# Expert weights spread by a lane shuffle instead of a matmul, with weights laid out by part and a reordered start, in a two-layer transformer kernel

## The chip, the cores and the metric

The kernel runs on the 8 cores of one Trainium2 chip. Each core computes one of the 8 batch entries by itself, with the same weights; nothing is exchanged between cores. The metric is the device time of one execution in microseconds, taken on the slowest core. TensorE does the matmuls and writes them to PSUM, VectorE, ScalarE and GpSimd do the elementwise work, and SyncE and ScalarE issue the transfers.

## The reference

The input has 8 entries of 256 tokens x 256 features. There are two layers, and each is an attention step and a feed-forward step with adaptive layer norm (shift, scale and gate come from a product of a condition vector with a 256 x 1536 matrix). The step around which the change turns is the mixture of experts of the first layer:

```python
E, MOE_D, K = 16, 176, 6
scores = softmax(h @ gate_w.T)                # 256 tokens x 16 experts
topk_w, topk_idx = top_k(scores, K)
cw = zeros((T, E)).at[arange(T)[:, None], topk_idx].add(topk_w)
for e in range(E):
    g = h @ w_gate[e].T                       # 256 x 176
    u = h @ w_up[e].T
    out = silu(g) * u @ w_down[e].T           # 256 x 256
    y = y + cw[:, e:e + 1] * out
```

The second layer has a differential attention and a dense feed-forward network of inner width 1024, `silu(gate) * up @ w_down.T`.

## The kernel before

The 16 x 176 = 2816 inner rows of all experts lie one after another and are cut into 22 tiles of 128 rows, whatever expert a row belongs to; the dense network of the second layer adds 8 such tiles, numbers 22 to 29. Every tile is computed for all 256 tokens, with the inner rows on the partitions. Since the matmul's fast format (fp32r) is not exact, weights and activations are split into a high and a low part and each product is made of three: high x high, high x low, low x high. One tile is

- 12 up products (`mlp_tensor_up`, L822): gate and up, two halves of the features, three terms;
- a Silu on ScalarE (L875), its product with the up half on VectorE (L894, act);
- for experts, the weighting: the spreading product (`mlp_tensor_weights`, L852) multiplies the 0/1 matrix `which` (expert x inner row) with the expert weights of the tokens (`cw_rows`), so that each inner row holds the weight of its expert for each token; VectorE multiplies this into act (L899, weighted), into the same PSUM bank, 3 or 4 by turns;
- the high part on ScalarE (L888), the low part on VectorE (L907);
- 6 down products (`mlp_tensor_down`, L863), two halves of the tokens by three terms, summed in two PSUM banks over all tiles.

`mlp_tensor` runs up three tiles ahead of down and the spreading product two ahead. The order on each engine is that of its instructions in the program; semaphores join the engines. The weights of a tile are loaded by SyncE (`weights_load`, L746, 384 KB) into `RAW_SLOTS` raw buffers, and split into `W_SLOTS` = 8 pairs of high (L754 on ScalarE, L756 on GpSimd) and low parts (L762 on GpSimd). The first six tiles are split by GpSimd alone during attention 0 (the early splits).

The router (`router_vector`, L996 to L1028) computes the softmax and the top 6 on VectorE, tokens on partitions, and writes the kept weights as a high and a low part (L1026, L1028) into `cw`; TensorE turns them (L981), ScalarE copies them to `cw_rows` (L993).

The 0/1 matrix is loaded as bytes into the space of `o` (L1598, 88 KB), and GpSimd widens it (L1750) after its third early split. `o` is written by attention 0's output scaling (L709), which waits for that. The scaling stands on VectorE behind the four gate steps (`gate_vector`, L198 to L206), which make the gate that GpSimd then multiplies into `wo` (`gate_weights`, L495). The last step, L206, reads two SBUF tensors.

At the start SyncE issues in this order: the condition (cond), the shift and the scale columns of the modulation matrix (L1588, L1589), the attention weights, the rest of the modulation matrix, wo and small tables, then the raw tiles. ScalarE issues x and the constants. TensorE runs 14 warm matmuls (`keep_clock`, L107), the shift columns (L153), 2 warm matmuls, the scale columns (L153), the transposes of the normalised x (L265), 2 warm matmuls, and the projection (L308) on h, which ScalarE (L272) and VectorE (L279) make from the transposes and the columns. VectorE first clears both unused halves of `k_pad` (L1775), then computes the norm's statistics. Layer 1's modulation and attention weights are loaded in ten pieces between the expert tiles (`BESIDE`, L1606 to L1614).

## Time and profile before

| | before |
|---|---|
| three runs | 188.40, 188.83, 189.12 us; median 188.83 |
| profiled execution | 189.47 us; span of its slowest core (4) 187.4 us, others 185.5 to 187.2 |
| granted clock, by core | 0.997 to 1.000 |
| busy in the span | TensorE 173.5 us (93%), VectorE 119.7, ScalarE 106.5, GpSimd 93.6 |
| chain that ended last, by engine | TensorE 71%, VectorE 10%, ScalarE 7%, issue 5%, DMA 5% |
| chain, by line | L822 22%, L863 10%, L1174 5%, wmod transfer 4%, L153 3%, L107 3% |

The stages on core 4: start to 11.4 us, attention 0 to 46.8, norm and router to 51.8, experts to 103.7, attention 1 to 163, dense network to 184, output to the end. An instruction's time is that between its start and its end in the trace; those of one engine overlap at their ends, so the distance from start to start is what one costs in a row of several. Busy shares are averages over stages with different limits; which wait ends last in a stage tells what bounds it.

### The profile page before, as it was taken

To read this page: it belongs to the slowest core of one execution; us is meant where nothing else is said; L and a number is where in the kernel's file an instruction comes from. 1 tells how busy PE (TensorE), PEld (TensorE's weight loads), DVE (VectorE), ACT (ScalarE), POOL (GpSimd) and SP (SyncE) were. 2 spreads that over 40 slices of the span, in tenths; PEclk is the share of its full clock that TensorE was granted. 3 is DMA by queue.
4 is the path that set the end of the run, shared out by engine and by line. 5 is a ranking of instruction groups with operands and counts; after the bars stand their busy time and mean duration, and the time that the engine had idled before them with its cause. 6 is when DMAs were issued, how large, how long until landed. Compare 5 with 4: busy or idle time off the path is not lost.

```text
span 187.4 us, 3902 instructions; the slowest of 8 cores (185.5 to 187.4 us)
## 1 busy us (share of the span) xinstructions
PE 173.5 (93%) x1376; PEld 137.9 (74%) x1381; DVE 119.7 (64%) x308; ACT 106.5 (57%) x232; POOL 93.6 (50%) x97
## 2 busy tenths in 40 slices
PE   7898999879899999999999999798999888999992
PEld 2455896546599999999998887665565555789982
DVE  5528896774767666555555789698663566645543
ACT  4327968674358666666666329915667873154340
POOL 8821599981008888888885046482365730000000
PEclk9999999999999999999999999999999999999999
DMA  4999444350001799999997100000000000000001
GB/s 97 242 302 296 172 122 131 87 169 1 0 0 41 183 268 244 245 256 263 227 299 230 57 0 0 3 0 2 1 7 1 4 2 0 3 0 0 3 0 56
DMA packets 9458, 18.82 MB, mean 100 GB/s; under 512 B 1440, under 2 KB 4288, under 8 KB 9440
## 3 DMA queue, kind: packets, MB, share of 16 engines
q1 hardware_dynamic: 9152, 18.24, 34.4%
q10 hardware_dynamic: 288, 0.34, 0.7%
q8 instruction: 11, 0.18, 0.4%
q14 instruction: 7, 0.06, 0.1%
HBM read 18.28 MB, written 0.26 MB: 99 GB/s over the span
## 4 chain that ended last, share of the span: by engine, by line
PE 71%; DVE 10%; ACT 7%; issue 5%; DMA 5%; SPq 1%; POOL 1%; DVEq 0%; ACTq 0%; POOLq 0%
PE ps L822 22%; PE ps L863 10%; PE ps L1174 5%; DMA wmod<-in_wmod 4%; PE ps L153 3%; PE ps L107 3%; PE ps L308 3%; PE ps L1163 2%; PE ps L608 2%; PE ps L549 2%; PE ps L1124 2%; PE ps L595 2%; PE ps L1207 2%; PE ps L434 2%; PE ps L852 1%
## 5 line engine op out<-in xcount | busy, mean ns | idle before, releaser
L762 POOL TENSOR_TENSOR w_lo<-w_raw,w_hi 128x768 fp32r<-128x768 f32 x30 | 55.4, 1853 | 32.0 <-ACT w_hi L754 23.7
L822 PE MATMUL ps<-q_rows,w_hi 128*128 128x256 f32 x240 | 44.5, 284 | 0.0
L822 PEld LDWEIGHTS ps<-q_rows,w_hi 128*128 128x128 f32 x240 | 37.4, 192 | 0.4 <-issue 0.4
L822 PE MATMUL ps<-q_rows,w_lo 128*128 128x256 f32 x120 | 33.7, 283 | 0.0
L863 PE MATMUL ps<-w_hi,q_rows 128*128 128x256 f32 x120 | 26.2, 285 | 0.5 <-DVE q_rows L907 0.5
L754 ACT ACTIVATE w_hi<-w_raw 128x768 fp32r<-128x768 f32 x24 | 20.1, 845 | 9.3 <-PE ps L863 8.8
L822 PEld LDWEIGHTS ps<-q_rows,w_lo 128*128 128x128 f32 x120 | 23.0, 192 | 0.0
L863 PEld LDWEIGHTS ps<-w_hi,q_rows 128*128 128x128 f32 x120 | 20.7, 191 | 0.9 <-DVE q_rows L907 0.9
L899 DVE TENSOR_TENSOR ps<-probs,ps 128x256 f32<-128x256 f32 x22 | 9.4, 429 | 17.9 <-PE ps L852 17.9
L1436 POOL TENSOR_SCALAR_AFFINE_SELECT probs<-probs 128x256 f32<-128x256 f32 (+1 forms) x24 | 11.7, 492 | 13.3 <-ACT probs L1277 13.2
L875 ACT ACTIVATE probs<-ps 128x256 f32<-128x256 f32 x30 | 11.5, 384 | 11.7 <-PE ps L822 11.7
L894 DVE TENSOR_TENSOR probs<-probs,ps 128x256 f32<-128x256 f32 x30 | 12.6, 419 | 7.9 <-ACT probs L875 6.3
L107 PE MATMUL ps<-warm 128*128 128x512 bf16 x48 | 16.1, 440 | 1.4 <-DVE warm L1771 1.3
L1277 ACT ACTIVATE probs<-ps 128x512 f32<-128x512 f32 x24 | 13.7, 584 | 6.1 <-PE ps L1163 5.4
L863 PE MATMUL ps<-w_lo,q_rows 128*128 128x256 f32 x60 | 17.0, 283 | 0.0
L695 DVE TENSOR_REDUCE maxima<-ps 128x2 f32<-128x512 f32 x16 | 10.5, 688 | 2.3 <-PE ps L549 2.2
L1329 DVE TENSOR_REDUCE unit_maxima<-ps 128x2 f32<-128x512 f32 x16 | 10.4, 685 | 1.9 <-PE ps L1126 1.5
L863 PEld LDWEIGHTS ps<-w_lo,q_rows 128*128 128x128 f32 x60 | 11.5, 191 | 0.0
L308 PE MATMUL ps<-w_attn,h 128*128 128x256 f32 (+2 forms) x48 | 10.9, 383 | 0.3 <-DVE h L279 0.3
L665 ACT ACTIVATE probs<-ps 128x512 f32<-128x512 f32 x16 | 9.0, 591 | 3.3 <-PE ps L583 3.2
L308 PEld LDWEIGHTS ps<-w_attn,h 128*128 128x128 f32 x48 | 7.9, 190 | 3.6 <-issue 1.9
L107 PEld LDWEIGHTS ps<-warm 128*128 128x128 bf16 x53 | 5.8, 113 | 6.1 <-issue 3.2
(179 smaller groups left out, 352.0 us busy)
## 6 DMA issues: line engine op xcount, KB each, us to landing
w_raw<-in_w_tiles SPq DMA_DIRECT2D x30, 384.0 KB, 4.9
wmod<-in_wmod SPq DMA_DIRECT2D x8, 256.0 KB, 5.6
w_attn<-in_w_attn SPq DMA_DIRECT2D x4, 320.0 KB, 6.0
w_attn<-in_w_attn SPq DMA_DIRECT2D x2, 512.0 KB, 10.0
wmod<-in_wmod SPq DMA_DIRECT2D x1, 1024.0 KB, 10.8
x_tokens<-in_x ACTq DMA_DIRECT2D x1, 256.0 KB, 3.6
w_attn<-in_w_attn SPq DMA_DIRECT2D x1, 256.0 KB, 8.3
q_rows<-max_rows SPq DMA_DIRECT2D x16, 2.0 KB
```

The lines of the kernel that those rows point to most:

```text
L107: pe.matmul(c.ps[:, bank, :], c.warm[:, 0:P], c.warm[:, :], start=True, stop=True)
L308: mm = pe.matmul(c.ps[:, bank, at:at + hi - lo], c.h[:, k, t * P:(t + 1) * P], c.w_qkv[:, k, lo:hi], start=(k == 0), stop=(k == KD - 1))
L695: v.tensor_reduce(c.maxima[h // PER_GROUP][:, :, h:h + 1], ps[:, row0_bank(h), :].rearrange("p (q k) -> p q k", q=BT), AX.X, ALU.max).then ...
L754: eng.activation(w.hi[t % W_SLOTS][:], w.raw[:, t % RAW_SLOTS, :], ACT.Copy).then_inc(w.hi_done, 1)
L762: g.tensor_tensor(w.lo[t % W_SLOTS][:], w.raw[:, t % RAW_SLOTS, :], w.hi[t % W_SLOTS][:].bitcast(F32), ALU.subtract)\
L822: mm = pe.matmul(c.ps[:, up_bank(n), part * T:(part + 1) * T], a[:, at:at + P], b[:, k, :], start=(first and e == 0), stop=(last and e == ...
L863: mm = pe.matmul(c.ps[:, y_bank(t), 0:D], a[:, n % 2, t * P:(t + 1) * P], b[:, 2 * KD * P:], start=(n == m.first and e == 0), stop=(n == m ...
L875: a.activation(c.silu[:, n % 2, :], c.ps[:, up_bank(n), 0:T], ACT.Silu).then_inc(m.sems.silu_done, 1)
L894: v.tensor_tensor(c.act[:, n % 2, :], c.silu[:, n % 2, :], c.ps[:, up_bank(n), T:2 * T], ALU.mult)\
L1277: a.activation(c.probs[:, m % PROB_SLOTS, :], ps[:, key_bank(m), :], ACT.Exp, scale=SCALE).then_inc(o.exp_done, 1)
L1329: v.tensor_reduce(o.maxima[p][:, 1, i:4:2], by_half(bank), AX.X, ALU.max).then_inc(o.max_done, 1)
L1436: g_.affine_select(out=at, in_=at, compare_op=ALU.is_ge, fill=0.0, base=0, pattern=[[0, count], [1, P]], channel_multiplier=-1).then_inc(o ...
```

## The change

The expert rows are reordered on the host so that a lane shuffle can spread the weights. Tile n < 16 holds 128 rows of expert n. The 48 rows that each expert has left go to tiles 16 to 21 in blocks of 16, so that every quadrant of 32 partitions holds two experts' blocks (`expert_rows`, `expert_lanes`). The router writes the kept weights into a 128-wide `cw`: in each quadrant 16 lanes with all experts and 4 lanes with the experts that this quadrant needs in the last tiles. TensorE turns it into PSUM bank 6, and VectorE shuffles it from there into bank 3 or 4, one tile ahead of its use (`spread_weights`). The 0/1 matrix, `cw_rows`, the load of 88 KB, its widening on GpSimd and ScalarE's copy are gone, and so is the wait of the output scaling for them. `cw` is no longer split into a high and a low part.

There are seven raw buffers for four. The modulation matrix is laid out by part (shift, scale, gate, ...), the attention weights by the pieces in which they are loaded, so that each load has one row per partition. Layer 1's projection weights are loaded in one piece once attention 0's projection is done; its wo comes in one piece beside tile 23. GpSimd's wait for wo moves into `gate_weights`.

At the start cond goes to ScalarE's queue behind x. TensorE turns the normalised x before the scale columns, with three warm matmuls behind them in place of two and two. VectorE clears one unused half of `k_pad`, ScalarE the other in four pieces after its small activations. In the last two tiles of either network the down products begin with the terms of the activation's high part, and wait for the low part ahead of the last two products.

```diff
 W_TILES = MOE_TILES + FFN_TILES
 WT = 2 * KD * P + D
-RAW_SLOTS = 4
+RAW_SLOTS = 7
...
-BESIDE = (12, 14, 15, 17, 18, 20, 21, 23, 24, 26)
-ATTN_PIECE = 640
+BESIDE = (14, 15, 17, 18, 20, 21)
+WO_BESIDE = 23
...
         for k in range(KD):
             mm = pe.matmul(c.ps[:, mo.columns_bank, mo.columns_at + COLS * j:mo.columns_at + COLS * (j + 1)],
-                           c.wmod[:, k, mo.base + j * P:mo.base + (j + 1) * P],
+                           c.wmod[:, mo.part_of + j // KD, k, (j % KD) * P:(j % KD + 1) * P],
                            c.cond_silu[:, mo.layer, k:k + 1].to_broadcast([P, COLS]), start=(k == 0), stop=(k == KD - 1))
...
-def mlp_tensor_up(pe, c, m, n, between=None):
...
     else:
         terms = [(a, b, k) for k in range(KD) for a, b in ((hi, c.h_hi), (hi, c.h_lo), (lo, c.h_hi))]
         products(0, terms, True, True)
-        if between is not None:
-            between()
         mm = products(1, terms, True, True)
     mm.then_inc(m.sems.up_done, 1)
 
 
-def mlp_tensor_weights(pe, c, m, n):
+def expert_lanes(n):
+
+    if n < E:
+        return [n] * VT
+    pair = 2 * ((n - E) // 3)
+    return [E + pair] * HW + [E + pair + 1] * HW
+
+
+def spread_weights(v, c, m, n):
 
     if n == 0:
-        pe.wait_ge(c.cw_out, 1)
-    wait_from_one(pe, m.sems.lo_done, n - 1)
-    pe.matmul(c.ps[:, 3 + n % 2, 0:T], c.which[:, n * P:(n + 1) * P], c.cw_rows[:, :], start=True, stop=True)\
-        .then_inc(m.sems.cw_done, 1)
+        v.wait_ge(c.cw_turned, 1)
+    wait_from_one(v, m.sems.lo_done, n - 1)
+    v.stream_shuffle(weighted_act(c, n), c.ps[:, 6, T:2 * T], expert_lanes(n)).then_inc(m.sems.cw_spread, 1)
...
 def mlp_tensor_down(pe, c, m, n):
     w = m.w
-    pe.wait_ge(m.sems.lo_done, n + 1)
     hi, lo = w.hi[n % W_SLOTS], w.lo[n % W_SLOTS]
     terms = ((c.act_hi, hi), (c.act_hi, lo), (c.act_lo, hi))
-    for t in range(BT):
-        for e, (a, b) in enumerate(terms):
-            mm = pe.matmul(c.ps[:, y_bank(t), 0:D], a[:, n % 2, t * P:(t + 1) * P], b[:, 2 * KD * P:],
-                           start=(n == m.first and e == 0), stop=(n == m.last and e == len(terms) - 1),
-                           skip_group_check=True)
-        if n == m.last and t == 0:
+
+    order = [(t, e) for t in range(BT) for e in range(3)]
+    if n >= m.last - 1:
+        order = [(0, 0), (0, 1), (1, 0), (1, 1), (0, 2), (1, 2)]
+        pe.wait_ge(m.sems.hi_done, n + 1)
+    else:
+        pe.wait_ge(m.sems.lo_done, n + 1)
+    for t, e in order:
+        a, b = terms[e]
+        if n >= m.last - 1 and (t, e) == (0, 2):
+            pe.wait_ge(m.sems.lo_done, n + 1)
+        mm = pe.matmul(c.ps[:, y_bank(t), 0:D], a[:, n % 2, t * P:(t + 1) * P], b[:, 2 * KD * P:],
+                       start=(n == m.first and e == 0), stop=(n == m.last and e == 2), skip_group_check=True)
+        if n == m.last and (t, e) == (0, 2):
             mm.then_inc(m.sems.first_done, 1)
     mm.then_inc(w.used, 1)
...
     if m.weigh:
         v.wait_ge(m.sems.act_done, n + 1)
-        v.wait_ge(m.sems.cw_done, n + 1)
-        v.tensor_tensor(weighted_act(c, n), c.act[:, n % 2, :], c.ps[:, 3 + n % 2, 0:T], ALU.mult)\
+        v.wait_ge(m.sems.cw_spread, n + 1)
+        v.tensor_tensor(weighted_act(c, n), c.act[:, n % 2, :], weighted_act(c, n), ALU.mult)\
             .then_inc(m.sems.weighted, 1)
 
 
@@ -911,20 +921,14 @@
 def mlp_tensor(pe, c, m, turn_weights):
     ahead = 3
 
-    def first_weights():
-        for n in range(2):
-            mlp_tensor_weights(pe, c, m, n)
-
     mlp_tensor_up(pe, c, m, m.first)
     mlp_tensor_up(pe, c, m, m.first + 1)
     if m.weigh:
         turn_weights()
-    mlp_tensor_up(pe, c, m, m.first + 2, first_weights if m.weigh else None)
+    mlp_tensor_up(pe, c, m, m.first + 2)
     for n in m.tiles:
         if n + ahead <= m.last:
             mlp_tensor_up(pe, c, m, n + ahead)
-        if m.weigh and n + 2 <= m.last:
-            mlp_tensor_weights(pe, c, m, n + 2)
...
+        if m.weigh and n == 0:
+            spread_weights(v, c, m, 0)
         mlp_vector_act(v, c, m, n)
         if n > m.first:
             mlp_vector_lo(v, c, m, n - 1)
+        if m.weigh and n < m.last:
+            spread_weights(v, c, m, n + 1)
         if m.first + 2 <= n < m.first + 2 + GATE_STEPS:
             gate_vector(v, c, mo, n - m.first - 2)
...
 def router_tensor_turn(pe, c, r):
-    pe.wait_ge(r.cw_done, 1)
+    pe.wait_ge(r.cw_cleared, 1)
+    pe.wait_ge(r.cw_done, 2)
     for t in range(BT):
-        mm = pe.transpose(c.ps[0:2 * E, 7, t * P:(t + 1) * P], r.cw[:, t, :], c.ident)
+        mm = pe.transpose(c.ps[:, 6, T + t * P:T + (t + 1) * P], r.cw[:, t, :], c.ident)
     mm.then_inc(r.cw_turned, 1)
 
 
 def router_scalar_exp(a, r):
     a.wait_ge(r.below_top, 1)
     a.activation(r.e_raw[:], r.centred[:], ACT.Exp).then_inc(r.exped, 1)
-
-
-def router_scalar_out(a, c, r):
-    a.wait_ge(r.cw_turned, 1)
-    a.wait_ge(c.which_cleared, 2)
-    a.activation(c.cw_rows[0:2 * E, :], c.ps[0:2 * E, 7, 0:T], ACT.Copy).then_inc(r.cw_out, 1)
...
-    v.tensor_tensor(r.kept[:], r.kept[:], r.share[:], ALU.mult).then_inc(r.step, 1)
-    v.wait_ge(r.step, 7 + 2 * BT)
-    v.tensor_copy(r.cw[:, :, 0:E].bitcast(F32R), r.kept[:]).then_inc(r.step, 1)
-    v.wait_ge(r.step, 8 + 2 * BT)
-    v.tensor_tensor(r.cw[:, :, E:2 * E].bitcast(F32R), r.kept[:], r.cw[:, :, 0:E], ALU.subtract).then_inc(r.cw_done, 1)
+    v.wait_ge(r.cw_cleared, 1)
+    lanes = r.cw[:].rearrange("p t (q l) -> p t q l", l=VT)
+
+    def to_quadrants(ap):
+        return ap[:].unsqueeze(2).to_broadcast([P, BT, P // VT, E])
+
+    def by_quadrant(ap):
+        return ap[:].rearrange("p t (i q) -> p t q i", q=P // VT)
+
+    v.tensor_tensor(lanes[:, :, :, 0:E], to_quadrants(r.kept), to_quadrants(r.share), ALU.mult).then_inc(r.cw_done, 1)
+    v.tensor_tensor(lanes[:, :, :, E:E + 4], by_quadrant(r.kept), by_quadrant(r.share), ALU.mult)\
+        .then_inc(r.cw_done, 1)
...
         @block.sync
         def _(sp):
-            sp.dma_start(c.cond[:], args.cond).then_inc(cond_in, 16)
-            sp.dma_start(c.wmod[:, :, 0:D], args.wmod[0][:, :, 0:D]).then_inc(mo0a.columns_in, 16)
-            sp.dma_start(c.wmod[:, :, D:2 * D], args.wmod[0][:, :, D:2 * D]).then_inc(mo0a.scale_in, 16)
-            w_qkv0 = args.w_attn[0][:, 0:KD * QKV].rearrange("p (k n) -> p k n", k=KD)
-            sp.dma_start(c.w_qkv[:, :, 0:512], w_qkv0[:, :, 0:512]).then_inc(q0.w_in, 16)
-            sp.dma_start(c.w_qkv[:, :, 512:QKV], w_qkv0[:, :, 512:QKV]).then_inc(q0.wv_in, 16)
-            sp.dma_start(c.wmod[:, :, 2 * D:], args.wmod[0][:, :, 2 * D:]).then_inc(mo0b.columns_in, 16)
-            sp.dma_start(c.wo, args.w_attn[0][:, KD * QKV:]).then_inc(wo_in, 16)
+            sp.dma_start(c.wmod[:, 0, :, :], args.wmod[0][:, 0, :, :]).then_inc(mo0a.columns_in, 16)
+            sp.dma_start(c.wmod[:, 1, :, :], args.wmod[0][:, 1, :, :]).then_inc(mo0a.scale_in, 16)
+            sp.dma_start(w_attn[:, 0:KD * BANK], args.w_attn[0][:, 0:KD * BANK]).then_inc(q0.w_in, 16)
+            sp.dma_start(w_attn[:, KD * BANK:KD * QKV], args.w_attn[0][:, KD * BANK:KD * QKV]).then_inc(q0.wv_in, 16)
+            sp.dma_start(c.wmod[:, 2:, :, :], args.wmod[0][:, 2:, :, :]).then_inc(mo0b.columns_in, 16)
+            sp.dma_start(c.wo, args.w_attn[0][:, KD * QKV:]).then_inc(o0.wo_in, 16)
             sp.dma_start(c.consts[:, C_FIRST:], args.consts[:, C_FIRST:]).then_inc(rest_in, 16)
             sp.dma_start(lam_in[:], args.lam).then_inc(lam_loaded, 16)
             sp.dma_start(c.gn[:], args.gn).then_inc(gn_in, 16)
-            sp.dma_start(which_raw, args.expert_of).then_inc(which_in, 16)
             sp.dma_start(r.gate_w[:], args.gate_w).then_inc(r.gate_in, 16)
             for t in range(EARLY_SPLITS + RAW_SLOTS):
                 weights_load(sp, w, args.w_tiles, t)
+
+            sp.wait_ge(q0.qk_done, BT)
+            sp.wait_ge(q0.v_done, BT)
+            sp.dma_start(w_attn[:, 0:KD * QKV], args.w_attn[1][:, 0:KD * QKV]).then_inc(q1.w_in, 16)
 
             sp.wait_ge(o0.y_done, BT)
             for t in range(EARLY_SPLITS + RAW_SLOTS, W_TILES):
                 weights_load(sp, w, args.w_tiles, t)
                 if t == BESIDE[0]:
                     sp.wait_ge(mo0b.sems.gate_product, 2)
-                if t in BESIDE[:6]:
-                    piece = slice(D * BESIDE.index(t), D * BESIDE.index(t) + D)
-                    sp.dma_start(c.wmod[:, :, piece], args.wmod[1][:, :, piece])\
+                if t in BESIDE:
+                    part = BESIDE.index(t)
+                    sp.dma_start(c.wmod[:, part, :, :], args.wmod[1][:, part, :, :])\
                         .then_inc(mo1a.columns_in if t in BESIDE[:2] else mo1b.columns_in, 16)
-                elif t in BESIDE:
-                    piece = slice(ATTN_PIECE * (BESIDE.index(t) - 6), ATTN_PIECE * (BESIDE.index(t) - 5))
-                    sp.dma_start(w_attn[:, piece], args.w_attn[1][:, piece]).then_inc(q1.w_in, 16)
+                if t == WO_BESIDE:
+                    sp.dma_start(c.wo, args.w_attn[1][:, KD * QKV:]).then_inc(o1.wo_in, 16)
             attention1_sync(sp, c, o1)
...
             keep_clock(pe, c, 7, 14)
             pe.wait_ge(cond_silu_done, 1)
             modulation_tensor(pe, c, mo0a, 0, KD)
-            keep_clock(pe, c, 7, 2)
-            modulation_tensor(pe, c, mo0a, KD, 2 * KD)
             pe.wait_ge(consts_in, 16)
             norm_tensor(pe, c, norm0a)
-            keep_clock(pe, c, 7, 2)
+            modulation_tensor(pe, c, mo0a, KD, 2 * KD)
+            keep_clock(pe, c, 7, 3)
             qkv_tensor_project(pe, c, q0)
             qkv_tensor_turn(pe, c, q0, 0, 6)
-            pe.wait_ge(pads_set, 2)
+            pe.wait_ge(pads_set, 5)
             pe.wait_ge(fills, FILLS)
             attention0_tensor(pe, c, q0, o0, mo0a, mo0b)
 
...
             a.dma_start(c.x[:], args.x).then_inc(x_in, 16)
+            a.dma_start(c.cond[:], args.cond).then_inc(cond_in, 16)
             a.dma_start(c.consts[:, 0:C_FIRST], args.consts[:, 0:C_FIRST]).then_inc(consts_in, 16)
             a.wait_ge(cond_in, 16)
             a.activation(flat(c.cond_silu), flat(c.cond), ACT.Silu).then_inc(cond_silu_done, 1)
             a.preload_act_table_set("natural_log_exp_and_others")
             a.wait_ge(eps_set, 1)
             norm_scalar_rstd(a, c, norm0a)
+            a.wait_ge(warm_set, 1)
+            for piece in range(4):
+                a.activation(c.k_pad[1][0:64, 2 * piece:2 * piece + 2, :],
+                             c.warm[0:64, :].rearrange("p (j n) -> p j n", j=2), ACT.Copy).then_inc(pads_set, 1)
             norm_scalar(a, c, norm0a)
             for t in range(BT):
                 qkv_scalar_plain(a, c, q0, t)
@@ -1686,7 +1696,6 @@
             mlp_scalar_split(a, c, moe, norm0b)
             router_scalar_exp(a, r)
             mlp_scalar_tile(a, c, moe, 0)
-            router_scalar_out(a, c, r)
...
                 g.memset(m[:], 0.0).then_inc(fills, 1)
+            g.memset(r.cw[:], 0.0).then_inc(r.cw_cleared, 1)
 
             g.wait_ge(norm0a.sems.xn_done, BT)
-            g.memset(c.which[:].bitcast(F32), 0.0).then_inc(c.which_cleared, 1)
-            g.memset(c.cw_rows[:].bitcast(F32), 0.0).then_inc(c.which_cleared, 1)
             g.wait_ge(consts_in, 16)
             g.wait_ge(rest_in, 16)
             g.tensor_copy(c.ident_bf[:], c.ident).then_inc(bf_done, 1)
             g.tensor_copy(c.mask_bf[:], c.consts[:, C_MASK:C_MASK + 2 * P]).then_inc(bf_done, 1)
             g.wait_ge(q0.q_lo, BT)
             for t in range(EARLY_SPLITS):
-                if t == 3:
-                    g.wait_ge(c.which_cleared, 2)
-                    g.wait_ge(which_in, 16)
-                    g.tensor_copy(c.which[0:2 * E, :], which_raw).then_inc(c.which_done, 1)
                 weights_hi(g, w, t, False)
                 weights_lo(g, w, t)
-            g.wait_ge(wo_in, 16)
             for f in range(GROUPS):
                 gate_weights(g, c, o0, f, mo0a)
...
-            for half in range(2):
-                other = slice(64 * (1 - half), 64 * (1 - half) + 64)
-                v.memset(c.k_pad[half][other, :, :].bitcast(F32), 0.0).then_inc(pads_set, 1)
+            v.memset(c.k_pad[0][64:P, :, :].bitcast(F32), 0.0).then_inc(pads_set, 1)
...
+def expert_rows():
+
+    rest = P // HW
+    order = []
+    for e in range(E):
+        order += [e * MOE_D + i for i in range(P)]
+    for n in range(E, MOE_TILES):
+        pair, block = 2 * ((n - E) // 3), (n - E) % 3
+        for quadrant in range(P // VT):
+            for half in range(2):
+                e = 4 * (pair + half) + quadrant
+                first = e * MOE_D + (rest + block) * HW
+                order += range(first, first + HW)
+    return np.array(order)
...
+    def by_part(m):
+        return halves(m).reshape(128, 2, 6, 256).transpose(0, 2, 1, 3)
```

## Rows read from the trace of the kernel before

**Rows 1.** Chain of waits, 60 to 70 us: start, length, what.
```profile
65.39 0.12 PE ps L852
65.51 0.72 PE ps L863 x6
```

**Rows 2.** Windows: stretch, length; busy PE, PEld, DVE, ACT, POOL; clock; DMA share; GB/s.
```profile
60.55:83.35 22.80, 22.80 (x193) 22.80 (x192) 13.55 (x36) 15.02 (x31) 18.68 (x12) 1.00 0.89 240
168.24:179.04 10.80, 10.80 (x92) 10.80 (x92) 5.81 (x16) 4.17 (x11) 0.00 (x0) 1.00 0.01 2
```

**Rows 3.** Timeline of VectorE, 54 to 68 us: start, length, instruction.
```profile
54.79 0.19 DVE L1028 TENSOR_TENSOR cw<-kept,cw 128x32 fp32r<-128x32 f32 x1
...
56.73 0.41 DVE L894 TENSOR_TENSOR probs<-probs,ps 128x256 f32<-128x256 f32 x1
57.18 0.43 DVE L899 TENSOR_TENSOR ps<-probs,ps 128x256 f32<-128x256 f32 x1
...
65.61 0.43 DVE L899 TENSOR_TENSOR ps<-probs,ps 128x256 f32<-128x256 f32 x1 [0.87 <-PE ps L852]
65.95 0.42 DVE L907 TENSOR_TENSOR q_rows<-ps,q_rows 128x256 fp32r<-128x256 f32 x1
66.28 0.82 DVE L206 SCALAR_TENSOR_TENSOR gate0b<-gate_sign,gate_size 128x256 f32<-128x256 f32 x1
```

**Rows 4.** Timeline of VectorE, 30 to 41 us.
```profile
33.99 0.45 DVE L702 STREAM_SHUFFLE roped<-ps 128x256 f32<-128x256 f32 x1
...
37.99 1.74 DVE L206 SCALAR_TENSOR_TENSOR gate0a<-gate_sign,gate_size 128x256 f32<-128x256 f32 x1
39.65 0.41 DVE L709 TENSOR_TENSOR o<-ps,roped 128x256 f32<-128x256 f32 x1
```

**Rows 5.** Timeline of GpSimd, 12 to 60 us.
```profile
20.86 0.83 POOL L756 CAST w_hi<-w_raw 128x768 fp32r<-128x768 f32 x1 [2.90 <-DMA w_raw<-in_w_tiles]
...
28.90 2.52 POOL L1750 CAST which<-o 32x2816 fp32r<-32x2816 uint8 x1
...
37.62 1.83 POOL L762 TENSOR_TENSOR w_lo<-w_raw,w_hi 128x768 fp32r<-128x768 f32 x1
```

**Rows 6.** Instructions of line 206: count, duration min/median/max in ns, starts, form.
```profile
L206 DVE SCALAR_TENSOR_TENSOR gate1a<-gate_sign,gate_size x1: 424/424/424, 109.0 to 109.0; 128x256 f32<-128x256 f32 x1
```

**Rows 7.** Timeline of TensorE, 24 to 53 us.
```profile
40.21 0.64 PE L595 MATMUL ps<-probs,values 128*32 128x256 f32 x8 [0.90 <-DVE o L709]
```

**Rows 8.** Timeline of all engines and queues, 0 to 24 us.
```profile
0.80 0.39 SPq L1587 DMA_DIRECT2D cond<-in_cond  x1
...
1.25 5.62 PE L107 MATMUL ps<-warm 128*128 128x512 bf16 x14 [1.25 <-DVE warm L1771]
...
3.95 1.76 DVE L1775 MEMSET k_pad<- 64x2048 f32 x1 [0.48 <-issue]
4.14 1.28 ACT L1670 ACT_TABLE_LOAD   x1
...
9.11 1.07 PE L153 MATMUL ps<-cond_silu,wmod 128*128 128x64 f32 x8 [0.32 <-DMA wmod<-in_wmod]
...
10.02 0.61 PE L265 MATMUL ps<-consts_t,ln_xn 128*128 128x128 f32 x4
...
10.75 0.54 DVE L279 TENSOR_SCALAR h<-ps,scale0a,shift0a 128x256 f32<-128x256 f32 x1 [0.30 <-PE ps L265]
...
11.39 5.40 PE L308 MATMUL ps<-w_attn,h 128*128 128x512 f32 x16 [0.33 <-DVE h L279]
...
18.85 0.59 ACT L445 ACTIVATE k_pad<-ps 64x512 fp32r<-64x512 f32 x1
```

**Rows 9.** Transfer issued at line 1589: its issue, and time to landing.
```profile
L1589 SPq DMA_DIRECT2D wmod<-in_wmod x1: 602/602/602, 2.0 to 2.0; - x1
...
DMA to landing us min/median/max: 7.0/7.0/7.0
```

**Rows 10.** Timeline of TensorE, 176 us to the end.
```profile
182.23 0.39 PE L863 MATMUL ps<-w_hi,q_rows 128*128 128x256 f32 x1 [0.31 <-DVE q_rows L907]
```

66 lines of the change are left out of this document (29 added, 37 removed).

## The prediction

> **What bounds the kernel now.** I read the chain of waits first. From 51.8 to 103.7 us it is almost nothing but two lines of matmuls, twelve up products (L822) and six down products (L863) per expert tile, and between them stands one spreading product (L852), 0.12 us long on the chain [rows 1]. The table of windows prices a tile. Ten expert tiles took 22.80 us, 2.28 each, with TensorE busy throughout and 19 weight loads to a tile (192, the edges included). Five tiles of the dense layer, whose loop has no spreading product, took 10.80 us, 2.16 each, with 18 loads, at the same granted clock of 1.00 [rows 2]. So one matmul of this loop is 0.12 us of the span, by two views. The other engines have room: in ten tiles VectorE was busy 13.55 us, ScalarE 15.02, GpSimd 18.68 [rows 2]. Two other places are bound by something else: the start, to 11.4 us, by a transfer and a short chain behind it [rows 8, 9], and the stretch around 38 to 40 us by one slow VectorE instruction [rows 4, 7].
>
> The sum is made against the profiled execution, 189.47 us (span 187.4). The median of the three runs is 188.83, 0.64 below it; I take the differences off the median.
>
> **The spreading product.** Twenty-two matmuls leave TensorE, 22 x 0.12 = 2.64 us, all in the stretch where it hardly idles. In their place VectorE runs 22 shuffles from one PSUM bank into another. The nearest row is the shuffle of attention 0, 128x256 from PSUM into SBUF: 0.45 us [rows 4]. VectorE's instructions of this size take 0.41 to 0.43 but follow each other 0.34 us apart (65.61, 65.95), and 0.45 where one waits for the result of the one before (56.73, 57.18) [rows 3]; the shuffle gets 0.35 the same way. A tile becomes 0.45 (act) + 0.34 (weighted) + 0.45 (low part, whose result the shuffle waits for) + 0.35 (shuffle) = 1.6 us, under 2.16. Today VectorE waits 0.87 us in a tile for L852 [rows 3]; this goes, as the shuffle runs a tile ahead. A gate step (four tiles) adds 0.34, 1.95, still under; the last of them took 0.82 [rows 3], for which VectorE's lead must serve once. ScalarE needs 1.5 for a tile and GpSimd 1.9 [rows 2], both under 2.16. So TensorE stays the bound: -2.64. The bounds are -2.0, if the first tiles run short (the first shuffle stands ahead of the first act product, and the first down product may wait 0.1 to 0.5 for that), and -2.8.
>
> Queued behind each shuffle's wait for the low part are the next act product and with it ScalarE; both have more than a tile of lead. The weight loads must run at 393 KB in 2.16 us, 182 GB/s, where the loop now moves 240 [rows 2], and seven raw buffers for four ask for each tile three tiles sooner. The loads stand behind two new waits of SyncE (for attention 0's projections, done long before the queue gets there): 0.
>
> **The router.** Three small VectorE instructions, 0.19 us the last of them [rows 3], become two, and ScalarE's copy of the result goes, which nothing on TensorE waits for afterwards. I take one instruction less, -0.15, within 0 and -0.3.
>
> **GpSimd and the slow gate step.** The widening of the 0/1 matrix leaves GpSimd: 2.52 us at 28.90, between the third and the fourth of six early splits, the last of which ends at 37.62 + 1.83 = 39.45 [rows 5]. On VectorE the last gate step took 1.74 us from 37.99, and the output scaling behind it started at 39.65 [rows 4]. The same instruction took 0.42 us with GpSimd idle [rows 6]. Both its inputs lie in SBUF, and it ended 0.28 us after GpSimd's split, so I read it as held by that split. TensorE's value products waited 0.90 us for the scaling [rows 7]. After the change the six splits take 16.1 us (2.68 each: 18.6 from 20.86 to 39.45, less 2.52) from the landing of the first raw tile, now 20.86 [rows 5]. The gate step comes with all else 1.1 us earlier (below), at 36.9. The splits are over by then if they start before 20.8, and their load stands in a queue that has 88 KB less and starts 0.46 us sooner. Then the step takes 0.42, and of the 1.3 us that it gives up the value products get their 0.90; next late behind them are ScalarE's exponentials. I take -0.9; bounds 0 (the splits still cover the step) and -1.1.
>
> The Trainium skill has a rule for this (SBUF — State Buffer, Who interferes with whom): a VectorE instruction with two SBUF inputs is locked out for the whole of a GpSimd instruction that reads SBUF and began first, one with a single SBUF input outside the two-port modes is not. The trace agrees (1.74 against 0.42). By this rule the shuffles, whose one input is in PSUM, run freely beside GpSimd's splits. Were the 1.74 us the instruction's own, the sum would be smaller by the 0.9.
>
> **The head.** Now: the warm matmuls end at 1.25 + 5.62 = 6.87; the second half of the modulation columns starts at 9.11, released by its transfer; transposes 10.02, h 10.75, projection 11.39 [rows 8]. That transfer was issued at 2.00 and landed 7.0 us later [rows 9], at 9.0. After: cond, whose issue stands first in SyncE's queue (0.39 us and a gap [rows 8]), goes to ScalarE's, so the weights are issued 0.46 us sooner, and a row is 2 KB in one piece, not two of 1 KB; I expect the landing between 7 and 8.2. The transposes move ahead of these columns and need the normalised x. VectorE clears one half of k_pad, not two, so it no longer comes to x only at 3.95 + 1.76 = 5.71; ScalarE's table load sets the pace instead: 4.14 + 1.28 [rows 8], plus some 0.4 for cond queued behind x, is 5.9, small activations 0.7, and x is normalised by 7.3. TensorE then runs the first columns from 6.9 to 7.8 (0.91 to the next instruction, as 9.11 to 10.02), transposes 0.45, the second columns from 8.25 to 9.32 (1.07). Two small copies, 0.3; h at 9.64; projection 0.64 later, 10.28: -1.1. With a landing only 0.46 sooner, columns from 8.55: -0.8. With one no sooner, -0.25. At best -1.2, since the warm matmuls are the start of the sum. What must hide: ScalarE's four clears of k_pad, 0.59 each by the nearest row, a copy of 64x512 [rows 8], run from 6.6 to 9.0, under h at 9.64; at 0.85 each they end at 10.0 and take back 0.36. Two warm matmuls fewer leave TensorE idle for under 0.7 us; behind an idle of 0.90 us elsewhere eight value products took 0.64 us at full pace [rows 7], so I charge nothing.
>
> **The ends of the loops.** In the last two tiles TensorE starts with the products of the high part and waits for the low part only ahead of the last two. At the kernel's end it waited until 182.23 for a low part [rows 10] that comes one VectorE instruction, 0.45, after the high part. But the first output block now ends one matmul (0.12) ahead of the second, not three (0.36), so the gated sum starts 0.24 later against the end: -0.2. The expert loop ends likewise with two such waits: -0.3. Bounds of both together -0.1 and -0.9.
>
> **Layout.** Modulation and attention weights by part, expert rows reordered: same matmuls, same bytes, 0. Layer 1's attention weights, four pieces among the expert loads, become one load in attention 0 and one piece (wo) later; no engine waits for either by the rows, 0. GpSimd's new wait for wo is met 10 us ahead.
>
> Sum: -2.64 - 0.15 - 0.9 - 1.1 - 0.5 = -5.3. Against 189.47 that is 184.2; against the median, 183.5.
>
> **Rivals.** B: the early gains fail in large part (the gate step stays slow, or a landing or ScalarE's clears hold h). Left are 2.64 + 0.15 + 0.5 and 0.5 of the head: 3.8, 185.0. For it: both hang on landings; against: the margins above. C: VectorE binds at about today's pace, 2.28, and the 2.64 are gone: 186.1. That needs a shuffle of 0.9 to 1.0 us. D, slower than before: in the expert loop the shuffle from PSUM to PSUM is so slow that VectorE sets a period above 2.28 + (2.65 + 0.94) / 22 = 2.44 us, from 1.2 us per shuffle on (1.25 + 1.2); at 1.3 it is 22 x 0.27 - 2.65 = +3.3, 192.1. Only the PSUM destination, which no shuffle here has, speaks for it; against it, L899 writes PSUM in 0.43 where others take 0.42 [rows 3]. E: the gains end in a wait that I don't see, within 0.5%, 188.8. F: head and tails give more, 181.8.
>
> **Numbers.** Forecast 0.62 (own range 182.4 to 184.6), B 0.22, C 0.06, D 0.03, E 0.03, F 0.04. The range 182.0 to 185.7 takes in the forecast, B and part of F. A difference of 0.5% (0.94 us) is about what a measurement of this kernel can tell from none. Faster 0.94, same 0.03, slower 0.03.
>
> **What would show it.** Ten expert tiles in 21.6 us with 18 loads each and TensorE busy throughout; no wait of the weighted product; gate0a at 0.42 us with the early splits over before it; the projection at about 10.3 us, h not held by ScalarE; under 0.3 us of wait ahead of the last down products. The forecast is wrong if TensorE idles in every expert tile (C, D), if gate0a still takes over 1 us, or if the columns at the start wait for a transfer beyond 8.6 us (B).

## The result, and the profile after

The changed kernel took **189.64 us** (median of 20 runs), the kernel before 188.86 (20 runs); the ratio is 1.0036, 95% interval 1.0024 to 1.0049. So no gain, where 183.5 was forecast. The profiled execution took 189.22 us, its slowest core 187.3. (On some chips the cores of one die show a mean granted clock below 0.99 in the kernel before as well; the time of a run there says little, and stage times are medians over the cores at 0.994 or more, called full-clock cores, unless said otherwise.) In the changed kernel this choice leaves out just the cores that its own start slows: 48 of 152 cores, over 19 of the 20 runs (the other took 201.9), were at full clock, and their median span was 183.1.

Spans and granted clocks of the cores, after:

```profile
core 0: 185.3 us, clock 0.991
core 1: 187.3 us, clock 0.982
core 2: 187.0 us, clock 0.982
core 3: 183.3 us, clock 0.995
core 4: 185.4 us, clock 0.991
core 5: 186.8 us, clock 0.982
core 6: 186.1 us, clock 0.982
core 7: 186.4 us, clock 0.989
```

Core 3 has the gain, the others have lost TensorE clock. The page of core 1 (40 slices of the span) shows where, at the very start:

```profile
PE   7679899989989999999999999798999888999992
PEclk9957999999999999999999999999999999999999
```

To see what each stage did, I read four marks on TensorE of every core: the first projection matmul, the gate product behind attention 0 (L173, now L172), the first up product and the gate product behind the experts. The stages, in us (medians don't add up exactly; the last two columns are good to 0.05):

```
                        projection  attention 0  norm,    experts  rest   span
                        starts at   to its gate  router
before, 8 cores         11.05       35.38        4.08     52.01    83.72  186.45
  core 4 (slowest)      11.39       36.28        4.08     51.99    83.66  187.4
after, core 3           11.63       35.33        4.08     48.62    83.64  183.3
after, core 1 (slowest) 14.61       36.27        4.08     48.63    83.71  187.3
```

The experts gave 3.38 us. On the slowest core the head took 3.22 of it back. The window that answers to [rows 2], ten expert tiles of core 1 (stretch, length; busy PE, PEld, DVE, ACT, POOL; clock; DMA share; GB/s):

```profile
64.44:86.04 21.60, 21.60 (x183) 21.60 (x182) 18.71 (x60) 15.02 (x30) 18.52 (x11) 1.00 0.91 258
```

2.16 us a tile, as forecast, with VectorE at 1.87. The head, which answers to [rows 8] (timeline, core 1: start, length, instruction, and in brackets the idle time before it and what ended that):

```profile
0.81 0.41 ACTq L1671 DMA_DIRECT2D x_tokens<-in_x  x1
...
1.25 0.45 ACTq L1672 DMA_DIRECT2D cond<-in_cond  x1
...
1.26 5.73 PE L106 MATMUL ps<-warm 128*128 128x512 bf16 x14 [1.26 <-DVE warm L1774]
...
7.33 0.75 DVE L235 BATCH_NORM_STATS2 ln_stats<-x_tokens 128x6 f32<-128x256 f32 x2 [3.86 <-DMA x_tokens<-in_x]
...
8.17 0.20 ACT L1675 ACTIVATE cond_silu<-cond 128x4 f32<-128x4 f32 x1 [4.68 <-DMA cond<-in_cond]
8.39 1.28 ACT L1676 ACT_TABLE_LOAD   x1
...
8.43 1.10 PE L152 MATMUL ps<-cond_silu,wmod 128*128 128x64 f32 x8 [1.44 <-ACT cond_silu L1675]
9.69 0.48 ACT L253 ACTIVATE ln_log_var<-ln_moments,eps 128x1 f32<-128x1 f32 x2
...
10.85 1.09 PE L264 MATMUL ps<-consts_t,ln_xn 128*128 128x128 f32 x4 [1.32 <-DVE ln_xn L244]
...
11.73 1.81 PE L152 MATMUL ps<-cond_silu,wmod 128*128 128x64 f32 x8
...
13.33 1.49 PE L106 MATMUL ps<-warm 128*128 128x512 bf16 x3
```

x and cond land by 7.3 and 8.2 us. TensorE runs out of warm matmuls at 6.99, idles 1.44 and 1.32 us, and then every matmul takes nearly twice its time: transposes 1.09 where they took 0.61, the columns 1.81 for 1.07 [rows 8].

Both waits of core 1 go back to cond. The columns need its Silu. The normalised x needs ScalarE's logarithm of the variance (L253), which stands behind that Silu and the table load of 1.28 us. On all eight cores the logarithm starts 1.52 us after the Silu, while x's own statistics are done earlier; so the late x by itself held nothing. The transposes also need the constants, the third transfer of ScalarE's queue: on cores 0, 5, 6 and 7 it was these that ended the second wait, of 1.42 to 1.70 us. What gates the start is thus ScalarE's queue behind x, cond first of all.

The granted clock of these stretches:

```profile
8.00:10.00 2.00, 1.10 (x8) 0.97 (x8) 0.35 (x3) 1.80 (x4) 0.00 (x0) 0.96 1.09 313
10.00:12.00 2.00, 1.15 (x6) 1.18 (x7) 0.73 (x2) 2.00 (x7) 0.00 (x0) 0.50 0.97 331
...
14.00:16.00 2.00, 2.00 (x4) 0.84 (x3) 0.78 (x3) 0.40 (x1) 0.00 (x0) 0.50 0.94 259
16.00:18.00 2.00, 2.00 (x5) 0.91 (x4) 0.00 (x0) 0.39 (x1) 0.63 (x2) 0.83 1.07 360
```

0.50 is 1.2 of 2.4 GHz, from 10 to 16 us, so the projection and the work behind it lose 0.94 (36.27 for 35.33 on core 3, which stayed at full clock).

### The profile page after: what moved, and what is told of

Read it like the earlier page. It is cut to its first block, busy times and chain, and to the rows that moved or that the text cites. A ratio compares the mean times of both kernels' runs of the same rounds, so it can differ in the third digit from the quotient of the medians.

```text
span 187.3 us, 3902 instructions; the slowest of 8 cores (183.3 to 187.3 us)
## 1 busy us (share of the span) xinstructions
PE 173.3 (93%) x1358; PEld 137.1 (73%) x1358; DVE 125.8 (67%) x350; ACT 108.2 (58%) x235; POOL 88.6 (47%) x95
## 4 chain that ended last, share of the span: by engine, by line
PE 73%; ACT 8%; DVE 7%; DMA 5%; issue 3%; POOL 1%; SPq 0%; DVEq 0%; ACTq 0%; POOLq 0%
PE ps L820 23%; PE ps L874 12%; PE ps L1184 5%; PE ps L106 4%; DMA cond<-in_cond 4%; PE ps L307 3%; PE ps L152 3%; PE ps L596 2%; PE ps L1173 2%; PE ps L609 2%; PE ps L584 2%; PE ps L550 2%; PE ps L1134 2%; PE ps L264 2%; PE ps L1217 2%
## 5 line engine op out<-in xcount | busy, mean ns | idle before, releaser
L106 PE MATMUL ps<-warm 128*128 128x512 bf16 x52 | 18.1, 454 | 1.3 <-DVE warm L1774 1.3
L917 DVE TENSOR_TENSOR q_rows<-ps,q_rows 128x256 fp32r<-128x256 f32 x22 | 9.3, 422 | 5.4 <-ACT q_rows L898 5.3
L696 DVE TENSOR_REDUCE maxima<-ps 128x2 f32<-128x512 f32 x16 | 10.5, 688 | 2.3 <-PE ps L550 2.2
L307 PE MATMUL ps<-w_attn,h 128*128 128x256 f32 (+2 forms) x48 | 11.8, 405 | 0.0
L307 PEld LDWEIGHTS ps<-w_attn,h 128*128 128x128 f32 x48 | 8.4, 202 | 4.0 <-issue 2.5
## 6 DMA issues: line engine op xcount, KB each, us to landing
wmod<-in_wmod SPq DMA_DIRECT2D x1, 1024.0 KB, 11.4
```

Of the source, the lines that this page charges most:

```text
L106: pe.matmul(c.ps[:, bank, :], c.warm[:, 0:P], c.warm[:, :], start=True, stop=True)
L307: mm = pe.matmul(c.ps[:, bank, at:at + hi - lo], c.h[:, k, t * P:(t + 1) * P], c.w_qkv[lo // BANK][:, k, lo % BANK:lo % BANK + hi - lo], s ...
L696: v.tensor_reduce(c.maxima[h // PER_GROUP][:, :, h:h + 1], ps[:, row0_bank(h), :].rearrange("p (q k) -> p q k", q=BT), AX.X, ALU.max).then ...
```

## The experiments

Theory Q: cond and x, issued beside the weights and no longer ahead of them, land late; TensorE idles and the clock falls. Rival R: the rest of the new head does it (the order on TensorE, the clears on ScalarE).

**Cond first again** on SyncE's queue, all else as changed.

```diff
+sp.dma_start(c.cond[:], args.cond).then_inc(cond_in, 16)
 sp.dma_start(c.wmod[:, 0, :, :], args.wmod[0][:, 0, :, :])...
-a.dma_start(c.cond[:], args.cond).then_inc(cond_in, 16)
```

> The changed kernel with one line moved: cond is again the first transfer of SyncE's queue, and not the second of ScalarE's. Theory Q (the queues): in the changed kernel the weight transfers start 1.4 us earlier, x and cond share the 16 DMA engines with them and land at 7.2 and 8.1 us, TensorE idles for want of cond and then of the normalised x, and its clock falls. With cond ahead of the weights, x and cond land by 4.5 us, the projection starts at 10.3 to 10.8 us, the granted clock of all cores is 0.998 or more, and the time is 183.5 to 184.5. Rival R (the rest of the new head: four clears on ScalarE, transposes ahead of the scale columns, fewer warm matmuls): the projection stays at 12.5 to 14.6 us and the time at 188.5 to 190.

Measured: 185.87 us (6 runs), ratio to before 0.983, interval 0.981 to 0.986. The start does what Q says; the time is above the 183.5 to 184.5 expected, since cores 4 to 7 lost clock in the experts, which the last section shows. On core 1 (timeline):

```profile
3.88 0.20 ACT L1675 ACTIVATE cond_silu<-cond 128x4 f32<-128x4 f32 x1 [0.88 <-DMA cond<-in_cond]
...
4.20 0.75 DVE L235 BATCH_NORM_STATS2 ln_stats<-x_tokens 128x6 f32<-128x256 f32 x2 [0.73 <-DMA x_tokens<-in_x]
...
6.45 1.08 PE L152 MATMUL ps<-cond_silu,wmod 128*128 128x64 f32 x8 [0.25 <-DMA wmod<-in_wmod]
...
7.36 0.61 PE L264 MATMUL ps<-consts_t,ln_xn 128*128 128x128 f32 x4
...
7.80 1.00 PE L152 MATMUL ps<-cond_silu,wmod 128*128 128x64 f32 x8
```

The projection starts at 9.97 (9.41 to 10.62 over the cores); the stages are 35.36, 4.08, 48.63 and 83.81, the span 181.95. One 2-KB transfer in another place is 3.8 us of the whole kernel (189.64 to 185.87). By 6.45 for 8.43 the columns start 2.0 sooner; of the other 2.9 up to the projection 1.5 are the wait for the normalised x (1.32 of idle in the rows above), and 1.4 the half clock: 0.4 in the transposes, 0.8 in the columns, 0.1 behind them.

**The whole old head** (the edit above, and the orders of TensorE and the two clears as before).

```diff
+keep_clock(pe, c, 7, 2)
+modulation_tensor(pe, c, mo0a, KD, 2 * KD)
 pe.wait_ge(consts_in, 16)
 norm_tensor(pe, c, norm0a)
-modulation_tensor(pe, c, mo0a, KD, 2 * KD)
-keep_clock(pe, c, 7, 3)
+keep_clock(pe, c, 7, 2)
...
-for piece in range(4):
-    a.activation(c.k_pad[1][0:64, 2 * piece:2 * piece + 2, :], ...)
...
-v.memset(c.k_pad[0][64:P, :, :].bitcast(F32), 0.0).then_inc(pads_set, 1)
+for half in range(2):
+    other = slice(64 * (1 - half), 64 * (1 - half) + 64)
+    v.memset(c.k_pad[half][other, :, :].bitcast(F32), 0.0).then_inc(pads_set, 1)
```

> The changed kernel with the whole head of the kernel before: cond first on SyncE, both k_pad clears on VectorE, warm matmuls and scale columns ahead of the transposes. Both theories: the projection starts at 11.2 to 11.4 us, and what is left of the change is attention 0 (-0.96), router (+0.15), experts (-3.27) and the last loop (-0.19), 184.4 to 184.8. Theory Q: the kernel with cond alone moved back is faster than this one by 0.4 to 1.1 us. Rival R: it is slower than this one by 3 us or more.

Measured: 186.97 (9 runs), ratio 0.985 (0.981 to 0.988); full-clock cores 182.3, projection at 10.53. R falls: with the whole old head the time is no better than with cond alone put back (185.87), so the new order and the clears are not what costs. Whether they bring anything isn't shown: the projection comes 0.56 later than in the run above, but five runs with cond first and the new head had medians of 9.97 to 10.75, and the full-clock cores differ by 0.2 (182.3 and 182.1).

**Only cond moved, in the kernel before.**

```diff
-sp.dma_start(c.cond[:], args.cond).then_inc(cond_in, 16)
 ...
 a.dma_start(c.x[:], args.x).then_inc(x_in, 16)
+a.dma_start(c.cond[:], args.cond).then_inc(cond_in, 16)
```

> The kernel before with one line moved: cond goes from the head of SyncE's queue to ScalarE's, behind x. Theory Q: this alone costs the head 2 to 4 us: cond lands at 7 to 8 us in place of 3.9, x at 6.5 to 7.5 in place of 4.4, the projection starts at 12.5 to 14.5 us in place of 11.4, some cores show a granted clock of 0.98 to 0.99; 191 to 193. Rival R: no change beyond 0.3 us from 188.9.

Measured: 188.91 (12 runs), ratio 0.999 (0.997 to 1.001), as R had it. Theory Q as written there was wrong. Core 3, the latest cond of the eight:

```profile
5.64 0.68 DVE L236 BATCH_NORM_STATS2 ln_stats<-x_tokens 128x6 f32<-128x256 f32 x2
...
6.18 0.21 ACT L1669 ACTIVATE cond_silu<-cond 128x4 f32<-128x4 f32 x1 [2.73 <-DMA cond<-in_cond]
```

Cond is used at 4.6 to 6.2 us (median 5.1) where it was at 3.2 to 4.2 (median 3.7), and x waits for VectorE, not for its transfer. The place of the issue alone isn't the cause. Besides the head of TensorE and ScalarE, what differs ahead of 8 us is the layout: rows of 2 KB in the modulation matrix where there were two of 1 KB. That made more runs, and the next two tell the layout from the rest of the head from either side.

**The kernel before, cond moved and the modulation matrix by part.**

```diff
-c.wmod = sb("wmod", [P, KD, 6 * D], F32)
+c.wmod = sb("wmod", [P, 6, KD, D], F32)
...
-sp.dma_start(c.wmod[:, :, 0:D], args.wmod[0][:, :, 0:D])...
+sp.dma_start(c.wmod[:, 0, :, :], args.wmod[0][:, 0, :, :])...
```

> The kernel before, with two edits: cond moved to ScalarE's queue behind x, which alone cost nothing there, and the modulation matrix laid out by part, so that each load of it has one row of 2 KB to a partition in place of two of 1 KB. Nothing else of the change is in it. Theory Q (the two together delay the small transfers): silu starts at 6 to 8.5 us in place of 4.6 to 6.2, x lands later than 4 us on most cores, the projection starts at 11.6 to 14.6 us, at half clock where TensorE had idled longest, and the slowest core takes 189.9 to 192. Rival (the loss also needs the rest of the new head, such as the order on TensorE or the clears on ScalarE): projection by 11.5 us, slowest core 188.3 to 189.3.

Measured: 190.89 (3 runs), ratio 1.012 (1.008 to 1.016), slower than either kernel. Core 6, span 189.6:

```profile
7.82 0.21 ACT L1669 ACTIVATE cond_silu<-cond 128x4 f32<-128x4 f32 x1 [4.32 <-DMA cond<-in_cond]
...
8.07 1.84 PE L153 MATMUL ps<-cond_silu,wmod 128*128 128x64 f32 x8 [1.87 <-ACT cond_silu L1669]
...
13.98 4.21 PE L308 MATMUL ps<-w_attn,h 128*128 128x512 f32 x8
```

Silu starts at 6.4 to 8.4 on the eight cores, and three of them lost clock (0.981 to 0.991); their projections start at 12.9 to 14.0, those of the other five at 10.5 to 11.4. So the two edits together make the loss, with nothing else of the new head there. They make it less often: on 7 of 24 cores over three runs, where 104 of 152 lost clock in the changed kernel. What makes it more frequent there is open; the transposes, which the new order puts earlier and which then wait for the constants, are one candidate.

**The changed kernel with its old rows of 1 KB**, cond still on ScalarE's queue.

```diff
-c.wmod = sb("wmod", [P, PARTS, KD, D], F32)
+wmod_rows = sb("wmod", [P, KD, PARTS, D], F32)
+c.wmod = wmod_rows[:].rearrange("p k a d -> p a k d")
...
 def by_part(m):
-    return halves(m).reshape(128, 2, 6, 256).transpose(0, 2, 1, 3)
+    return halves(m).reshape(128, 2, 6, 256)
```

> The changed kernel with cond, x and the constants on ScalarE's queue as it has them, but the modulation matrix laid out as before, in two rows of 1 KB to each partition and part, so that its packets are small again. Theory Q (late landings need both: the small transfers beside the weights and the weights in long rows): cond lands at 4.6 to 6.2 us, as it did in the kernel before with cond moved, the projection starts by 11.5 us and is 5.40 long, and the time is 186.0 to 187.2. Rival L (the layout has no part; it is the order of the queues with the rest of the new head): silu at 6.2 to 8.2, the projection at half clock on some cores, 189 to 190.

Measured: 190.46 (7 runs, on a chip with one such die; the kernel before 190.2 there), outside both ranges. The full-clock cores took 182.8 (before 186.1), but those of the changed kernel had 183.1 as well, so the evidence is the start. Silu comes at 4.6 to 5.6, the projection at 10.2 to 11.3 and 5.40 long, and over the seven runs 2 of the 28 cores of the other die lost clock, where 104 of 152 did in the changed kernel. Q's reading, with the layout as partner, holds for nearly all cores. The two that still lost (0.982, 186.2 and 186.7 us) say that rows of 1 KB alone are no full cure. What idled TensorE there isn't on record; in the profiled execution it waited up to 1.39 us (core 6) for the constants, behind cond in the same queue. The transfers issued by 9 us (the view of DMA: line, queue, KB each, us from issue to landing), first the changed kernel, core 1:

```profile
wmod<-in_wmod SPq DMA_DIRECT2D x2, 256.0 KB, 6.4
x_tokens<-in_x ACTq DMA_DIRECT2D x1, 256.0 KB, 6.4
...
cond<-in_cond ACTq DMA_DIRECT2D x1, 2.0 KB, 6.9
```

then with rows of 1 KB, core 6:

```profile
wmod<-in_wmod SPq DMA_DIRECT2D x2, 256.0 KB, 5.5
x_tokens<-in_x ACTq DMA_DIRECT2D x1, 256.0 KB, 3.2
...
cond<-in_cond ACTq DMA_DIRECT2D x1, 2.0 KB, 4.4
```

and with cond first, rows of 2 KB, core 1:

```profile
wmod<-in_wmod SPq DMA_DIRECT2D x2, 256.0 KB, 5.3
x_tokens<-in_x ACTq DMA_DIRECT2D x1, 256.0 KB, 3.3
...
cond<-in_cond SPq DMA_DIRECT2D x1, 2.0 KB, 3.1
```

x itself takes 6.4 us for 3.2, and cond sits behind x in one queue. Over all eight cores x took 3.8 to 6.4 us in the changed kernel, 2.6 to 3.4 with rows of 1 KB and 2.6 to 3.4 with cond first; cond took 4.9 to 6.9, 3.3 to 4.4 and 2.3 to 3.2. Smaller rows give x its time back; so does cond first, where the weight stream begins one issue (0.46 us) later. Which part of cond first does it isn't shown: no run delays the weights alone, with cond left behind x.

**x first on SyncE's queue**, cond and constants alone on ScalarE's.

```diff
+sp.dma_start(c.x[:], args.x).then_inc(x_in, 16)
 sp.dma_start(c.wmod[:, 0, :, :], args.wmod[0][:, 0, :, :])...
-a.dma_start(c.x[:], args.x).then_inc(x_in, 16)
```

> The changed kernel, but x goes first on SyncE's queue, ahead of the modulation weights, and only cond and the constants stay on ScalarE's queue. Looked at by cores whose granted clock is 0.994 or more, whose median span was 186.1 before, 183.1 after the change and 182.1 with cond first on SyncE's queue. Theory Q (whatever small transfer is issued ahead of the first 2-KB weight stream lands early, what is issued beside it lands late): x lands by 4 us, but cond still lands at 6 to 8 us, silu stays at 6.2 to 8.2, the warm matmuls run out, and the time stays at 188.5 to 189.7. Rival R (the weight stream begins later by one issue of 0.65 us, and that is enough for cond's 16-byte packets): cond lands before 5 us, projection by 10.6 us at full clock, 185.3 to 186.2.

Measured: 189.27 (7 runs, on the same chip), which lies in Q's range, but by the chip and not by the start. Full-clock cores took 182.15 (before on the same chip 186.1), and none of the 28 cores of the other die lost clock; silu at 3.65 to 4.24, projection at 9.87 to 10.75. Theory Q as I had written it here (cond late wherever it shares with the weights) is wrong; its rival is right. ScalarE's queue isn't slow as such: with cond first in it and x out of the way, cond lands in 3.0 us. The loss came where the long rows of the weights started together with x, and cond behind it.

**Cond first, rows of 1 KB.**

```diff
-c.wmod = sb("wmod", [P, PARTS, KD, D], F32)
+wmod_rows = sb("wmod", [P, KD, PARTS, D], F32)
...
+sp.dma_start(c.cond[:], args.cond).then_inc(cond_in, 16)
...
-a.dma_start(c.cond[:], args.cond).then_inc(cond_in, 16)
```

> Cond first on SyncE's queue (base, full-clock cores: projection at 9.97, span 182.0) and the modulation matrix in two rows of 1 KB. This is the change without its layout and without the moved cond. Theory (the layout by part is a small gain where cond leads, since the bytes land sooner): projection 0.2 to 0.8 us later than 9.97, full-clock core 182.2 to 182.8. Rival (same bytes, same time, as the prediction had it): 9.97 within 0.15, core 182.0. Third: the long rows cost even here, by x on ScalarE's queue, and the projection comes 0.2 or more sooner.

Measured: **184.51** (3 runs), ratio 0.977 (0.975 to 0.979), the best of all; no core of it was below 0.994. Projection 10.41 (10.05 to 10.73), full-clock cores 182.3. The five runs with rows of 2 KB and cond first had medians of 9.97 to 10.75 there, the middle one 10.22. So with cond ahead the layout is worth 0.2 at most, no more than runs differ by; the run with the old tails, below, says the same of the slowest core.

**Warm matmuls added** to the changed kernel.

```diff
-keep_clock(pe, c, 7, 14)
+keep_clock(pe, c, 7, 24)
 ...
+keep_clock(pe, c, 7, 4)    # between the first columns and the transposes
```

> The changed kernel with its late cond and x, but TensorE kept busy over the two idle stretches: 24 warm matmuls at the start for 14, and 4 more between the shift columns and the transposes. If the fall of the clock is what makes the slow cores slow (theory Q's second half), the granted clock is 0.998 or more on every core, the projection takes 5.4 us and not 6.2 to 6.9, it starts near 13.2 us in place of 14.6 on the slowest cores, and the time is 186.5 to 187.8. If the clock has no part in it, 189.5 to 190.5.

Measured: 188.87 (12 runs), ratio 1.000 (0.997 to 1.003), above the range expected. In eleven of the twelve runs cores of 4 to 7 were at 0.985 or less, most likely by the lower clock in the experts that the last section shows; full-clock cores took 184.9. In the twelfth, the profiled execution (187.56), every core was at 0.995 or more, the projection at 12.0 to 13.5 and 5.40 long. The clock of the start came back, but the cover is a cost of its own: on core 1 cond was used at 6.41, and TensorE was busy with warm matmuls until 9.4:

```profile
1.26 8.29 PE L106 MATMUL ps<-warm 128*128 128x512 bf16 x24 [1.26 <-DVE warm L1775]
...
6.41 0.21 ACT L1676 ACTIVATE cond_silu<-cond 128x4 f32<-128x4 f32 x1 [2.92 <-DMA cond<-in_cond]
...
9.38 1.00 PE L152 MATMUL ps<-cond_silu,wmod 128*128 128x64 f32 x8
```

With cond and x still late, the cores that were kept busy kept their clock, so it was the idle time that cost it; but the run doesn't price it.

**Old tails**, on cond first: the down-products of the last two tiles of each loop as before.

```diff
-if n >= m.last - 1:
-    order = [(0, 0), (0, 1), (1, 0), (1, 1), (0, 2), (1, 2)]
-    pe.wait_ge(m.sems.hi_done, n + 1)
-else:
-    pe.wait_ge(m.sems.lo_done, n + 1)
+pe.wait_ge(m.sems.lo_done, n + 1)
 for t, e in order:
...
-    if n >= m.last - 1 and (t, e) == (0, 2):
-        pe.wait_ge(m.sems.lo_done, n + 1)
```

> The same base with the down-products of the last two tiles of each loop in the order of the kernel before, and waiting for act_lo before the first of them. The expert stretch took 48.63 us in the base against 52.01 before; 22 spreading products of 0.12 make 2.64 of the 3.38. Theory (the new order gives 0.2 to 0.4 at the end of the experts' loop, 0.2 at the kernel's end): expert stretch 48.85 to 49.0, the last stretch 83.85 to 84.0, core 182.3 to 182.6. Rival (the order is hidden, and the 0.74 came from the start of the loop): 48.63 and 83.7 unchanged.

Measured: 185.02 (3 runs), ratio 0.979 (0.977 to 0.982), same chip as the 184.51. Experts 49.10 for 48.63, +0.47; the last stretch 83.64, no longer than with the new order. So the new order brings 0.47 at the experts' end and nothing at the kernel's end. Less those 0.47, this run equals the one with rows of 1 KB within 0.1: with cond ahead, the layout is worth nothing that these runs can tell.

**A product added** to each expert tile, on cond first, the shuffle kept.

```diff
+if m.weigh:
+    pe.matmul(c.ps[:, y_bank(0), D:2 * D], c.warm[:, 0:P], c.warm[:, 0:T], ...)
 mlp_tensor_down(pe, c, m, n)
```

> Same base (185.87, full-clock core 182.1). A matmul 128x256 in bf16 without use, as long as the spreading product was (0.12 us), goes ahead of each of the 22 expert down-products. The shuffle stays. Theory (TensorE alone sets the expert loop, its products add up): a tile takes 2.28 us instead of 2.16, the full-clock core is 2.4 to 2.7 us longer, 184.5 to 184.8. Rival V (VectorE, the weights' casts or their transfers nearly bind at 2.16 and have slack only by the product): less than 1.5 us longer, up to 183.6.

Measured: 189.85 (9 runs, on the chip of the run with x first); by full-clock cores: experts 50.83, +2.20 or 22 x 0.10; span 184.2, +2.1. (The added matmul disturbs the accumulation that shares its bank, so y isn't the reference's.) TensorE stayed busy throughout. Rival V, under 1.5 longer, falls, though the forecast 2.4 to 2.7 wasn't reached. One more product in a tile lengthens it by 0.10, nearly the 0.12 that the change took out; why not 0.12, with a bf16 product in place of an fp32r one, I didn't look into.

**Two more shuffles** to each expert tile, on cond first.

```diff
+v.stream_shuffle(c.ps[:, 3 + n % 2, T:2 * T], c.ps[:, 6, T:2 * T], expert_lanes(n))
+v.stream_shuffle(c.probs[:, 4 + n % 2, 0:T], c.ps[:, 6, T:2 * T], expert_lanes(n))
 v.stream_shuffle(weighted_act(c, n), c.ps[:, 6, T:2 * T], expert_lanes(n))
```

> The same base with two more shuffles to each expert tile, of the same source, one into a free half bank and one into a buffer that nothing reads. VectorE was busy 18.7 of 21.6 us over ten tiles; the two add 0.80 to 0.90 us a tile by the 0.45 us, pipelined to 0.35 to 0.45, of one. Theory (VectorE has 0.3 us of slack a tile, so it binds now): 2.5 to 2.75 us a tile, the expert stretch 7 to 12 us longer than 48.63. Rival (part of VectorE's 1.87 a tile is work of the gate and norm that runs once, the loop itself needs 1.6): 2.4 to 2.5 us a tile, 5 to 7 longer. Rival D' (shuffles of PSUM delay TensorE's writes in other banks): TensorE's own products get longer than 0.12 each.

Measured: 193.39 (3 runs), ratio 1.025 (1.021 to 1.029); experts 56.75, 8.1 longer, as the theory had it, but not by its account. The added time isn't spread evenly. The first down product comes 7.73 us after the first up product (6.34 before this edit), the next seven tiles take 2.27 to 3.08, where VectorE also does what it does once in the loop (four gate steps; at 3.08 small tables of layer 1); from there to the loop's end a tile takes 2.28. VectorE is the bound (core 4: windows, of a stretch with such work and of ten even tiles, and timeline):

```profile
70.00:80.00 10.00, 9.34 (x76) 8.93 (x75) 9.66 (x42) 6.37 (x12) 7.04 (x5) 1.00 0.75 234
77.02:99.77 22.75, 22.75 (x182) 22.13 (x180) 21.99 (x89) 16.16 (x31) 18.46 (x11) 1.00 0.68 190
```

```profile
71.19 0.42 DVE L919 TENSOR_TENSOR q_rows<-ps,q_rows 128x256 fp32r<-128x256 f32 x1
...
71.65 0.43 DVE L856 STREAM_SHUFFLE ps<-ps 128x256 f32<-128x256 f32 x1
...
72.00 0.45 DVE L857 STREAM_SHUFFLE probs<-ps 128x256 f32<-128x256 f32 x1
...
72.35 0.43 DVE L858 STREAM_SHUFFLE ps<-ps 128x256 f32<-128x256 f32 x1
```

The shuffle from PSUM to PSUM takes 0.43 and follows the last one at 0.35, as forecast. VectorE's even tile is 2.28 with three shuffles, so 1.6 with one, which is the prediction's sum and the rival's reading here: one fits under 2.16, three don't. TensorE's own products still start 0.12 apart, so rival D' falls.

**GpSimd refilled**, on cond first: four casts of 0.82 without use, so that its last early split runs beside the gate step.

```diff
 weights_hi(g, w, t, False)
+if t == 3:
+    for again in range(4):
+        g.tensor_copy(w.lo[4 + again][:], w.raw[:, 3, :])
 weights_lo(g, w, t)
```

> Base: the changed kernel with cond first on SyncE's queue (185.87, median full-clock core 182.1). Four casts of 0.82 us without use are put on GpSimd behind its fourth early cast, so that its last early subtraction (L760, two SBUF operands) runs from about 36.8 to 38.6 us, across the last gate step, which begins at 37.3 and took 0.43 us there. Theory (two SBUF operands on VectorE wait for a GpSimd instruction that began first): gate0a takes 1.2 to 1.8 us again, the first scaling of o comes 0.9 to 1.3 us later, attention 0 ends 0.6 to 1.0 us later, and the median full-clock core is 182.7 to 183.1. Rival (the slow gate step of before came from its four-slot buffers or its place, not from GpSimd): gate0a stays at 0.43 us, core 182.1.

Measured: 189.13 (6 runs, on the chip of the run with x first); full-clock cores 182.3, the attention stretch 35.37, both within 0.2 of the base. The splits ended earlier than I had placed them, so only their last part met the step, and on core 5 the step took (timeline, VectorE)

```profile
36.48 0.85 DVE L205 SCALAR_TENSOR_TENSOR gate0a<-gate_sign,gate_size 128x256 f32<-128x256 f32 x1
```

on core 4, which met none of it, 0.42. The slowing by GpSimd is real; the expected 1.2 to 1.8 for the step and the delay of 0.6 to 1.0 were missed. So short a meeting costs nothing here; the next section shows the long ones for which TensorE waited.

## Why the prediction was wrong

**The spreading product**, -2.64: right. A tile went from 2.28 to 2.16, VectorE carries the shuffle, and a product put back costs 0.10 a tile. The expert stretch gave 3.38 in all: 2.64, the tails' 0.47, and 0.27 that I didn't pin down; the first down product comes 6.34 us after the first up product (core 4, cond first) where it came 6.75 later, most of which are three spreading products. **The router**, -0.15: its turned weights came 0.12 sooner after the first up product, and none of that reached the time: the stretch of norm and router is 4.08 before and after.

**GpSimd and the slow gate step**, -0.9: right in its mechanism, wrong in its size for most cores. I read it on core 4, the slowest, as the cost of the kernel. On core 1 of the same execution of before (timeline, VectorE) it is

```profile
37.96 0.43 DVE L206 SCALAR_TENSOR_TENSOR gate0a<-gate_sign,gate_size 128x256 f32<-128x256 f32 x1
```

and value products waited for the scaling on cores 0 and 4 only, 1.13 and 0.90. Their attention stretch was 36.57 and 36.28 against 35.30 to 35.52 on the other six. The last split begins at 37.35 and 37.62 on these two and at 35.42 to 36.20 on the others, as their first raw tile lands, and only a late one covers the step. The change does remove the risk: 0.42 on core 1 after, no wait. For the kernel's time it counts more than for a median core, as the two were the slowest (187.2 and 187.4, the next 186.5): up to 0.9 in that execution, nothing in one where no core meets it. What the Trainium skill says of this (SBUF — State Buffer, Who interferes with whom), that a VectorE instruction with two SBUF inputs contends with a GpSimd instruction that reads SBUF, agrees with the traces: 1.97 and 1.74 beside a split, 0.85 half beside one, 0.42 without.

**The head**, -1.1: this step failed. "ScalarE's table load sets the pace instead", with "some 0.4 for cond queued behind x", took the landings of x and cond for fixed times after their issue. On core 1 cond took 3.1 us and x 3.3 with cond first, and 6.9 and 6.4 in the changed kernel. The chain that the prediction named (cond, the table load, the small activations, the normalised x) is the one that held; only its Silu came at 8.17, where the prediction had the table load behind it over by 5.9. The working looked only at what the head start did for the weights. The layout line, "same matmuls, same bytes, 0", is right by itself, but with the moved cond it is the other half of the cause: the moved cond alone cost nothing in the kernel before, the layout alone nothing with cond first, and both together bring the projection of core 1 from 9.75 to 14.61. And the line on the warm matmuls ("leave TensorE idle for under 0.7 us", "so I charge nothing") fell with it: the idle was 2.76 in two pieces, and half clock cost 1.4 ahead of the projection and 0.9 behind. With cond first, the head does most of what was forecast: the projection at 10.22 in the middle one of five runs, 0.8 sooner than the 11.05 before where 1.1 was forecast, and h not held by ScalarE's clears, which end by 8.4, ahead of h at 8.8 to 9.8.

**The ends of the loops**, -0.5: the sum came out by luck, as both of its terms were off: 0.47 at the experts (0.3 forecast), 0 for the kernel's end (0.2 forecast). There the gated sum starts 79.9 us after the experts' gate product with either order (core 5 of the runs with rows of 1 KB and with old tails), so the wait that goes in the last tile comes back as the later end of the first output block.

Rival B named the place, a landing that holds h at the start, but its mark wasn't met (columns that wait for their own transfer beyond 8.6 us: on core 1 they waited for cond, until 8.43), and it allowed no loss against before, only 0.5 kept of 1.1. None of the rivals had a head slower than before. With cond put back (and rows of 1 KB) a median core's span goes from 186.45 to 182.25: 0.64 from the head, 3.38 from the experts, 0.1 or less from any other stage. The slowest core, which sets the time, gained a little more on that chip (186.9 to 182.7, medians of the runs). The kernel then takes 184.51, inside the range.

## What to carry to other kernels

A DMA that is moved to another engine's queue leaves its place in the order of all transfers: ask what then starts ahead of it or beside it, and who waits for that, above all in a kernel's first microseconds, when small inputs gate everything. Price two edits together where both touch the same transfers; here longer rows of one queue came with later landings of the other. And read a stall on every core before it is charged to the kernel: the slowest core's stall may be the luck of its landings.

## What the runs showed of the hardware

Long rows of one queue slow another queue: with nothing changed but the row length of the modulation matrix (2 KB for 1 KB, same bytes), x took 4.9 us for 2.9 and cond 6.0 for 4.1, medians of the eight cores. The Trainium skill (DMA: Bandwidth & Descriptors, Queues, rings and completion order) says that each DMA engine serves its queues in turn, a whole packet at a time. If longer rows make those packets longer, SyncE's queue takes a larger share from ScalarE's; that is an inference, and no run here shows the turns. The direction agrees with the 4.9 and 2.9, but that with cond first, the weights one issue (0.46 us) later, x is back at 2.6 to 3.4 isn't explained by that, and stays open.

On one die of the chip that ran cond first (cores 4 to 7; here core 5), the granted clock fell in the middle of the experts, with TensorE busy throughout, and that cost 1.5 us (50.15 for 48.63):

```profile
64.00:70.00 6.00, 6.00 (x49) 0.86 0.89 244
70.00:76.00 6.00, 6.00 (x47) 0.81 0.96 257
76.00:82.00 6.00, 6.00 (x48) 0.85 0.91 263
```

(columns: stretch, length, busy PE, clock, DMA share, GB/s). It isn't the half clock that followed the idle time at the start. The Trainium skill (TensorE: Matmul & The Clock Gate, Part 1) knows a peak-current limit that takes a whole die to 13/16, which is 0.81; the middle window agrees. The slowest core was one of this die in all six runs, which is why their median is 185.87 and not some 184.5. How often this happens on that chip shows too. Kernels with the spreading product (before, and before with cond moved) had a core below 0.99 in 7 of 35 runs. The three kernels without it (cond first, old head, warm matmuls added) had one in 26 of 27. So the shorter tile met the lower clock more often there, and part of its gain goes back on such a chip; that the denser stream of matmuls is the reason wasn't tested.
